# A decoder layer on one core: three split products stacked to two full passes and a quarter, with the cross-attention pairs scheduled two ahead

## What was changed

Keys and values after the opening are computed by stacking the 288 rows of the three products: two matmuls of 128 rows for each group, and the last 32 rows of four groups by four matmuls in four row groups of the array, one behind the other in the program, at the end of the four groups. The repeated rows are made by DMA inside SBUF. Values are copied out of PSUM whole by ScalarE and moved into place by eight DMAs a pair; VectorE and GpSimd lose their copies. Scores of pair p+2 are computed in slot p, into the two banks that also take the transposes. The loops over slots are written out, and the counts ahead of the padding are taken after slot 14.

```diff
...
+        a_hi = sb("a_hi", [P, 2, HP, D], F32R)
+        a_lo = sb("a_lo", [P, 2, HP, D], F32R)
+        b_hi = sb("b_hi", [P, 2, HP, D], F32R)
+        a_left = split[:, 4, :].rearrange("p (a c d) -> p a c d", a=2, c=2)
+        b_left = split[:, 5, :].rearrange("p (a c d) -> p a c d", a=2, c=2)
...
+        z_all = sb("z_all", [P, 4, 2, HP, D])
+        z_in = z_all[:, 3, :, :, :]
...
+        ctxt_hi = sb("ctxt_hi", [P, 2, 256], F32R)
+        ctxt_again = sb("ctxt_again", [P, 2, 256], F32R)
+        ctxt_left = sb("ctxt_left", [P, 2, 256], F32R)
...
+        opening_ring = (bank[4], bank[6], bank[2], bank[3], bank[5])
+        ring = (bank[2], bank[3], bank[4], bank[5])
+        halves = (bank[0], bank[1])
+        o2_bank, rank_bank = bank[6][:, 0:P], bank[6][:, 400:408]
+        lg_bank = bank[7][:, 384:392]
...
+        def keys_of(p):
+
+            if p >= NT - 3:
+                return []
+            return [(KEYS, p // 2 + 1, g) for g in range(4, 8)] if p % 2 == 0 else [(KEYS, p // 2 + 2, g) for g in range(4)]
+
+        def values_of(p):
+
+            return [(VALUES, p + 2, g) for g in range(4)] if p < NT - 2 else []
+
+        order = opening + [g for p in range(NT) for g in keys_of(p) + values_of(p)]
...
+            def z_apart(p):
+
+                for half in range(2):
+                    sp.wait_ge(kz_ok, number[VALUES, p, 2 * half + 1] + 1)
+                    wait(sp, o2_ps, p - 2)
+                    for b in range(2):
+                        for h2 in range(2):
+                            sp.dma_start(z_all[L * h2:L * (h2 + 1), p % 3, b, 4 * half:4 * half + 4, :],
+                                         z_in[L * b:L * (b + 1), h2, 4 * half:4 * half + 4, :]
+                                         ).then_inc(z_in_ok[p % 3], 16)
+
+            def ctx_spread(n):
+
+                q = n % 2
...
+                sp.wait_ge(ctxt_lo_ok, n + 1)
+                for to, of_ in ((ctxt_hi[C:P, q, :], ctxt_lo[0:THIRD, q, :]),
+                                (ctxt_again[0:C, q, :], ctxt_hi[0:C, q, :]),
+                                (ctxt_again[C:P, q, :], ctxt_lo[THIRD:2 * THIRD, q, :])):
+                    sp.dma_start(to.bitcast(F32), of_.bitcast(F32)).then_inc(ctx_more_ok[q], 16)
+                for r in range(4):
+                    sp.dma_start(ctxt_left[THIRD * r:THIRD * (r + 1), q, :].bitcast(F32), ctxt_lo[2 * THIRD:C, q, :].bitcast(F32)
+                                 ).then_inc(ctx_more_ok[q], 16)
+
...
+            def group_most(n):
+
+                kind, at, g = order[n]
+                o = bank_of(n)
+                pe.wait_ge(kz_ok, was_of(n) + 1)
+                if kind == KEYS:
+                    q = at % 2
+                    pe.wait_ge(ctx_more_ok[q], ctx_more(at))
+                    for c in range(2):
+                        half = o[:, 256 * c:256 * (c + 1)]
+                        mm(half, a_hi[:, c, g, :], ctxt_hi[:, q, :], start=(c == 0), stop=False)
+                        mm(half, a_lo[:, c, g, :], ctxt_again[:, q, :], start=False, stop=False)
+                else:
+                    q, j = at // 2 % 2, at % 2
+                    pe.wait_ge(ctx_more_ok[q], ctx_more(at // 2))
+                    o = o.rearrange("p (a c d) -> p a c d", a=2, c=2)
+                    mm(o, ctxt_hi[:, q, P * j:P * (j + 1)], b_hi[:, :, 2 * g:2 * g + 2, :], start=True, stop=False)
+                    mm(o, ctxt_again[:, q, P * j:P * (j + 1)], b_lo[:, :, 2 * g:2 * g + 2, :], start=False, stop=False)
+
+            def groups_left(four):
+
+                if four and four[0][0] == KEYS:
+                    q = four[0][1] % 2
+                    for c in range(2):
+                        for r, (_, _, g) in enumerate(four):
+                            rows = slice(THIRD * r, THIRD * (r + 1))
+                            m = mm(bank_of(number[four[r]])[:, 256 * c:256 * (c + 1)], a_left[rows, g // 4, c, :],
+                                   ctxt_left[rows, q, :], start=False, stop=(c == 1))
+                            if c == 1:
+                                m.then_inc(kz_ps, 1)
+                for r, (kind, at, g) in enumerate(four):
+                    if kind == VALUES:
+                        q, j = at // 2 % 2, at % 2
+                        rows = slice(THIRD * r, THIRD * (r + 1))
+                        mm(bank_of(number[four[r]]).rearrange("p (a c d) -> p a c d", a=2, c=2),
+                           ctxt_left[rows, q, P * j:P * (j + 1)], b_left[rows, :, :, :], start=False, stop=True
+                           ).then_inc(kz_ps, 1)
 
...
-            def prob_transposes(p, s, last):
+            def prob_transposes(p):
+                pe.wait_ge(sub_ok, min(p + 2, NT))
                 pe.wait_ge(pn_ok, p + 1)
                 for half in range(2):
-                    if not (last and s >= 2):
-                        group_left(p, s, HALF_BEFORE[half], last)
                     for c in range(HP // 2):
                         at = HP * half + 2 * c
-                        t = nc.tensor.transpose(HALVES[half][:, P * c:P * (c + 1)],
+                        t = nc.tensor.transpose(halves[half][:, P * c:P * (c + 1)],
                                                 pn_sb[:, at:at + 2, :].rearrange("p a k -> p (a k)"), ident[:, :])
                     t.then_inc(pt_ready, 1)
 
...
+            def slot(p):
+
+                if p >= 1:
+                    router_logits(p - 1)
+                if p >= 2:
+                    ranks(p - 2)
+                prob_transposes(p)
+                if p == 0:
+                    pe.wait_ge(a_more_ok, 10 * 16)
+                    pe.wait_ge(b_more_ok, 6 * 16)
+                for g in keys_of(p):
+                    group_most(number[g])
+                groups_left(keys_of(p))
+                attend(p)
+                if p + 2 < NT:
+                    cross_scores(p + 2)
+                for n, g in enumerate(values_of(p)):
+                    if n == 2:
+                        x2_transpose(p)
+                    group_most(number[g])
+                groups_left(values_of(p))
...
+            for p in range(NT - 1):
+                slot(p)
+            expert_counts(PADDED)
+            fill(bank[5], 6)
+            prob_transposes(NT - 1)
+            fill(bank[5], 3)
+            attend(NT - 1)
             ranks(NT - 3)
...
+            def group_copy(n):
+
+                kind, at, g = order[n]
+                o = bank_of(n)
                 act.wait_ge(kz_ps, n + 1)
-                if g[1] == KEYS:
-                    m = a(kp_all[:, q, 2 * g[2]:2 * g[2] + 2, :], bank.rearrange("p (c t) -> p c t", t=256),
-                          ACT.Copy)
+                if kind == KEYS:
+                    m = a(kp_all[:, at % 2, 2 * g:2 * g + 2, :], o.rearrange("p (c t) -> p c t", t=256), ACT.Copy)
                 else:
-                    for b in ((1,) if shared(g) else (0, 1)):
-                        for h2 in range(2):
-                            m = z_copy(a, bank, q, g, b, h2, ACT.Copy)
+                    if g == 0 and at >= 1:
+                        act.wait_ge(z_in_ok[(at - 1) % 3], z_total(at - 1))
+                    m = a(z_in[:, :, 2 * g:2 * g + 2, :], o.rearrange("p (a c d) -> p a c d", a=2, c=2), ACT.Copy)
...
+            def slot(p):
                 prob_copy(p)
                 exps(p + 1)
...
+                for g in keys_of(p):
+                    group_copy(number[g])
+                if p >= 1:
+                    gate_exp(p - 1)
                 x2t_copy(p)
+                for g in values_of(p):
+                    group_copy(number[g])
+
...
+            def softmax_end(p):
+                sums(p)
+                reciprocals(p)
+                normalise(p)
+
+            def slot(p):
+                if p >= 2:
+                    read_ranks(p - 2)
+                if p >= 1:
+                    choose(p - 1)
+                softmax_end(p + 1)
+                if p % 2 == 0 and p // 2 + 2 < CB:
+                    split_ctx(p // 2 + 2)
                 add_x1(p)
                 stats2(p)
+                if p >= 2:
...
```

More of the change, by code:

```diff
@@ L138, in build_program @@
         rs2 = sb("rs2", [P, 1])
-        row = sb("row", [P, 2, ROW])
+        row = sb("row", [P, 3, ROW])
         x2t = sb("x2t", [P, P])
@@ L297, in build_program @@
         OPEN = len(opening)
[L298 to L312, removed]
@@ L372, in _, with ctx_load @@
                              ).then_inc(spare_ok, 16)
-            def ctx_load(n, slot):
+            def ctx_load(n):
                 sp.wait_ge(ctxt_lo_ok, n - 1)
[L376 to L380, removed]
+                sp.dma_start(ctxt[:, n % 2, :], ctxt_all[:, 256 * n:256 * (n + 1)]).then_inc(ctx_in_ok[n % 2], 16)
@@ new lines, in _ @@
+            ctx_load(2)
+            ctx_load(3)
+            ctx_spread(1)
+            sp.wait_ge(a_hi_ok, 4)
```

(185 more changed lines are left out.)

242 lines of the change are left out of this document (99 added, 143 removed).

## The program it belongs to

```python
scores = jnp.einsum('bqhd,bkhd->bhqk', q, k) * scale      # q = x Wq, k = ctx Wk, v = ctx Wv
attn = jax.nn.softmax(scores, axis=-1)
out = jnp.einsum('bhqk,bkhd->bqhd', attn, v).reshape(B, Nq, h * dh)
return out @ Wo + bo
...
idx = jnp.argmax(logits, axis=-1)                          # logits = x Wr + br
probs = jax.nn.softmax(logits, axis=-1)
gates = jnp.take_along_axis(probs, idx[..., None], axis=-1)[..., 0]
...
x = _layernorm(x + _L0_attn_ref(x, L0_attn_key_param_tokens, L0_attn_value_param_tokens), axis=-1)
x = _layernorm(x + _L0_xattn_ref(x, ctx_768, L0_xattn_Wq, L0_xattn_Wk, L0_xattn_Wv, L0_xattn_Wo, L0_xattn_bo), axis=-1)
x = _layernorm(x + _L0_ffn_ref(x, L0_ffn_W1, L0_ffn_b1, L0_ffn_W2, L0_ffn_b2, L0_ffn_Wr, L0_ffn_br), axis=-1)
```

## Where the time went without the edit

| what | us |
|---|---|
| median of 3 runs | 295.97 (295.7 to 296.59) |
| the profiled execution's own time; its span | 295.73; 294.0 |
| TensorE busy over the span | 273.9 (93%) |
| VectorE, ScalarE, GpSimd busy | 224.3, 206.2, 90.2 |
| VectorE busy between 110 and 125 | 12.53 of 15 |
| transposes of slot 0 begin (L693) | 61.5 |
| transposes of slot 14 begin (L693) | 214.05 |
| first tile load of the expert stage (L399) | 234.42 |
| last pair: residual add L1156 begins; rs of L468 done | 224.36; 226.22 |
| probability copies of one slot (L922), both halves | 1.08 |
| a residual norm's last step (L1168) | 0.34 |

### Profiler output for the unedited kernel

The page is one execution under the profiler, slowest core; times in us unless marked ns, Lnnn a source line. Parts: engine busy times, 40 slices in busy tenths (PEclk is TensorE's granted clock), DMA queues, the critical chain, the costliest instruction groups (busy, mean ns, idle before and its releaser), DMA issues.

```text
span 294.0 us, 6958 instructions
## 1 busy us (share of the span) xinstructions
PE 273.9 (93%) x2145; PEld 218.5 (74%) x2147; DVE 224.3 (76%) x749; ACT 206.2 (70%) x513; POOL 90.2 (31%) x148
## 2 busy tenths in 40 slices
PE   8999999999999999999999999999786799999950
PEld 4899987876877877876876876876564269999940
DVE  3458995998888887887887887887995627888860
ACT  2895566979878888888878987987564246666630
POOL 4014734001302202202202202202203203888884
PEclk9999999999999999999999999999999599999995
DMA  4999400000000000000000000000460021222110
GB/s 128 368 390 406 93 0 2 0 2 13 10 2 24 13 0 26 9 2 23 13 0 9 9 0 9 9 1 11 119 187 10 20 55 30 77 56 66 44 34 7
DMA packets 13021, 16.74 MB, mean 57 GB/s; under 512 B 1709, under 2 KB 10799, under 8 KB 12736
## 3 DMA queue, kind: packets, MB, share of 16 engines
q1 hardware_dynamic: 11600, 13.98, 14.4%
q0 software_dynamic: 1248, 2.14, 2.3%
q10 hardware_dynamic: 144, 0.26, 0.3%
HBM read 11.61 MB, written 5.22 MB: 57 GB/s over the span
## 4 chain that ended last, share of the span: by engine, by line
PE 75%; POOL 11%; DVE 6%; issue 5%; POOLq 1%; ACT 1%; DVEq 0%
PE b L681 10%; PE b L716 9%; PE b L627 6%; POOL out L515 6%; PE b L635 5%; PE b L628 5%; PE b L629 5%; PE b L576 5%; PE b L637 5%; PE b L636 5%; PE b L538 5%; PE b L693 4%; POOL kp_all L524 4%; PE b L552 1%; PE b L555 1%
## 5 line engine op out<-in xcount | busy, mean ns | idle before, releaser
L332 ACT ACTIVATE z_all<-b 64x256 f32<-64x256 f32 x184 | 69.6, 378 | 6.7 <-PE b L637 3.4
L476 POOL DMA_INDIRECT routed_rows<-row,posi x16 | 16.8, 1049 | 118.9 <-DVE posi L1201 118.5
L901 ACT ACTIVATE kp_all<-b 128x512 f32<-128x512 f32 x64 | 37.6, 596 | 17.2 <-PE b L629 15.5
L627 PE MATMUL b<-ctxt_hi,a_hi 96*128 96x256 f32 x128 | 39.6, 309 | 0.2 <-DVE split L1103 0.2
L628 PE MATMUL b<-ctxt_lo,a_hi 96*128 96x256 f32 x128 | 36.0, 282 | 0.0
L629 PE MATMUL b<-ctxt_hi,a_lo 96*128 96x256 f32 x128 | 36.0, 281 | 0.0
L982 ACT ACTIVATE kp_all<-b,kp_all 128x128 f32<-128x128 f32 x92 | 26.4, 371 | 13.7 <-PE b L814 13.7
L332 DVE COPY z_all<-b 64x256 f32<-64x256 f32 x72 | 29.8, 414 | 5.2 <-PE b L637 4.3
L681 PE MATMUL b<-kp_all,x1t 128*64 128x512 f32 x128 | 31.0, 605 | 1.8 <-POOL x1t L462 1.5
L716 PE MATMUL b<-z_all,pt_sb 128*64 128x128 f32 x512 | 31.5, 276 | 0.4 <-ACT pt_sb L922 0.3
L716 PEld LDWEIGHTS b<-z_all,pt_sb 128*64 128x64 f32 x512 | 27.7, 137 | 4.7 <-issue 2.2
(11 more groups left out here) (140 smaller groups left out, 573.1 us busy)
## 6 DMA issues: line engine op xcount, KB each, us to landing
ew_all<-in_experts SPq DMA_DIRECT2D x1, 2576.0 KB, 15.3
routed_rows<-pad_row SPq DMA_DIRECT2D x8, 264.0 KB, 3.2
w_all<-in_w SPq DMA_DIRECT2D x1, 2048.0 KB, 19.6
kp_all<-routed_rows SPq DMA_DIRECT2D x23, 66.0 KB, 1.9
x_in<-in_x SPq DMA_DIRECT2D x2, 512.0 KB, 7.0
x1t_all<-in_xt SPq DMA_DIRECT2D x3, 256.0 KB, 3.9
ctxt<-in_ctxt SPq DMA_DIRECT2D x8, 96.0 KB, 3.7
z_all<-in_wqt SPq DMA_DIRECT2D x1, 512.0 KB, 7.2
```

The source lines that it names most:

```text
L332: return copy(z_all[L * h2:L * (h2 + 1), q, pair, b, 2 * four:2 * four + 2, :], src, *how)
L627: mm(half, ah, ctxt_hi[:, q, :], start=True, stop=False)
L901: m = a(kp_all[:, q, 2 * g[2]:2 * g[2] + 2, :], bank.rearrange("p (c t) -> p c t", t=256), ACT.Copy)
```

## Expected

The prediction took the loop over the shared banks (10.9 us a slot) as the bound; the later opening and padding put the first load near 243 instead of 234.4, 8 us lost less some slack: 302 us, range 289 to 309.

## On the chip

The edit cost 4.3% of the run time.

The kernel takes 308.94 us after the change (308.06 to 310.06) against 296.13 before: slower, ratio 1.0434, 95% interval 1.0397 to 1.0472. The profiled execution has a span of 308.2 us against 294.0.

What follows compares the result with a forecast made beforehand.

Steps and rivals of the forecast that it cites:

- TensorE gets lighter, but the loop over the shared banks sets the slot: Pair stage: TensorE needs some 9.7 us a slot, the loop through VectorE and ScalarE 10.9; a slot wins almost nothing.
- TensorE about 1.4 us lighter a slot, if the four row groups run side by side: Pair stage: 24 half and 12 full passes a slot become 18 and 9, from 11.14 us to some 9.7.
- The opening about 1 us later: Start of the kernel: the opening ends about 1 us later, transposes of slot 0 near 62.5 us.
- the 216 that was forecast: End of the pair stage: slot 14 starts near 216 us instead of 214.
- The padding moves behind the attention of pair 14 and ends last: End of pair stage: padding at about 223 instead of 207.5, 14.4 us until pair 13's scatter, first load near 243.
- Less some slack in the loop: Final sum: 8 us lost is reduced by some unsized slack in the pair-stage loop, giving 302 us.

## Review

### Why the prediction had the direction right and the size too small

**The main cause.** The kernel lost 12.8 us (308.9 against 296.1) because the change made the pair stage no shorter and delayed its two ends. At the front, ScalarE's copy of the values of pair 1 waited for the one staging tile to be emptied by DMA, and the exponential of pair 0, which the transposes of slot 0 need, stood behind that copy; TensorE's clock fell after it had stood for the same copy. With the key groups put ahead of these values the exponential began 4.8 us earlier, the clock stayed up and the kernel took 301.8 us, 7.15 less. From the transposes of slot 0 to those of slot 14 it then took 153.4 us, against 152.7 before the change. At the back, the padding begins behind the attention of pair 14 and the scatter of pair 13 waits for it; with the padding begun 3.2 us earlier (counts taken sooner, and half of the last moves issued by GpSimd), on top of the reordered opening, the kernel took 298.7 us, another 3.1 less. The last 3.1 us to the level before lie in the same stretch, since the first tile load is still 3.3 us later than before, and slot 14 only 0.5; there the routing of the last pairs ends last, and 2.27 us of it are a wait for the scatter of pair 12. No run took that wait away, so this remainder is read from the trace and not shown by a run.

**TensorE gets lighter, but the loop over the shared banks sets the slot: right.** The prediction said that transposes, probability copies, exponential, softmax, norm, maximum and subtraction, one behind the other, take 10.9 us, where TensorE alone would need 9.7. With the clock up (key groups first in the opening) thirteen slots took 10.97 us each, against 11.11 before. A slot without key groups was no shorter than the others after the change (10.70 us, with 2.7 us in which TensorE stood). With the exponential put ahead of the probability copies, and nothing else changed, the slots fell to 10.54, clock dip at the start left out, and the kernel to 303.6 us.

**TensorE about 1.4 us lighter a slot, if the four row groups run side by side: wrong.** They did run side by side (four passes of 512 columns started within 0.01 us of each other and were busy 0.50 us, one of them 0.49), but a set cost nearly two full passes and not one. From its first pass to the next instruction it took 0.44 us at 512 columns, where one full pass takes 0.23, and 0.22 at 256 columns, where one takes 0.12; of the two 256-column sets of a slot the first updates no semaphore and the second does, and both took 0.22. From their first pass to what follows, keys took 2.5 us a slot instead of 3.0 and values about 2.6 instead of 3.0, of which the small passes behind lost some 0.2 again. With the exponential ahead of the probability copies the shortest full slots were 10.04 us with the stacking and 10.65 without: some 0.6 us, not 1.4. The Trainium skill, in the page "TensorE: Matmul & The Clock Gate", section "Why this matters for your kernels", gives 3.07 for four such tiles of 32 rows and 512 columns. Here the gain over four full passes is 4 x 0.23 / 0.44 = 2.1, and the measurement decides.

**The stacking: worth nothing here.** All four groups become ready together with their last 32 rows, so ScalarE's four copies begin late and hold up the probability copies (1.25 us behind the start of the transposes, 0.69 without the stacking), and the spread of the context needs seven DMAs for every second pair. With the stacking undone and the schedule kept the kernel took 305.8 us, 3.15 less; TensorE then set the slot, at 10.7 us, and the new order of the groups alone had made it some 0.4 us lighter. With the loop shortened by the earlier exponential the stacking made no difference: 303.6 us with it, 303.4 without, 10.54 and 10.56 us a slot. What it took off TensorE there went to the loop and to waits of up to 0.9 us for the spread. These edits were not tried together with the reordered opening.

**The opening about 1 us later: the term that was mis-sized.** It was 4.5 us later. The prediction had no term for the staging tile: SyncE issues the eight moves that empty it one behind the other, the last lands 6.7 us after the first is issued (52.30 to 59.04), and the exponential of pair 0 stood behind the copy that waited for it. Nor had it a term for the clock: at the lower level the first slot took 12.67 us, against 10.73 with the opening reordered, and the second dip, which no other profiled execution has, cost two slots another 1.2 us (23.26 against 22.06). So slot 14 began at 222.6 instead of the 216 that was forecast: 6.6 of the 8.1 us between 302 and the 310.06 of this execution.

**The padding moves behind the attention of pair 14 and ends last: right, and a little shorter than forecast.** From its offset to the scatter that waits it took 12.7 us (forecast 14.4), and from there to the first load 5.8 (forecast about 5.5). The offset came at 229.7 (forecast 223) because slot 14 was late.

**"Less some slack in the loop": wrong.** The terms added up to 304 (304.6 by its own times of the first load, 243 against 234.4), and some 2 us were taken off with no row to show them. There was no such slack: with the clock up the slots took 10.97 us, no less than the 10.9 that was counted.

### What to carry to other kernels

When passes are taken off the busiest engine, write down the loop through the other engines, bank reuse included, that becomes the longest, with a duration for each step; the gain ends there. A move by DMA between two engines has a price on the queue that issues it: count the issues one behind the other, and put work that doesn't need them between the producer and the next use of a single staging tile. When work is scheduled further ahead, see what that pushes back at the end: a chain with DMA latency in it (here the padding) must start as early as before.

### What the runs showed of the hardware

SyncE issued moves of 128 KB inside SBUF in 0.60 us each plus 0.04 us between two; with eight to sixteen DMAs a slot the queue itself came into the chain of waits (6% of the span). Four passes of 32 rows in four row groups ran at the same time and took about twice as long as one full pass: 0.44 us against 0.23 at 512 columns, 0.22 against 0.12 at 256. Two stops of 0.73 and 0.45 us were the only idle times of TensorE that the timeline shows between 50 us and the fall of its clock to the lower level at 61.7; in the run with the opening reordered it did not stop in that stretch and the clock stayed up. A scatter from GpSimd's queue that ran while SyncE's queue carried the padding took 4.30 us in the chain of waits (2.7 to 3.8 from issue to landing for the same scatter in the other runs), where the last scatter of the changed kernel, with the padding over, took 2.33.
